# The LoRA of v folded into the output projection's rows, most of q's fold put into attention, and the second sequence's layernorm run inside the last D stage

**Profiler page.** One profiled execution on the slowest core, in us unless ns is written; L12 is line 12 of the kernel. 1 busy time (PEld: TensorE's weight loads), 2 busy tenths in 40 slices (PEclk: granted clock), 3 DMA queues, 4 the chain that ended last, 5 costly groups with the idle time before them and its releaser, 6 DMA issues.

```text
span 3228.2 us, 45807 instructions; the slowest of 8 cores (3191.8 to 3228.2 us)
## 1 busy us (share of the span) xinstructions
PE 2844.3 (88%) x15716; PEld 1171.0 (36%) x16007; DVE 1612.6 (50%) x2376; ACT 1517.9 (47%) x1780; POOL 178.9 (6%) x177
## 2 busy tenths in 40 slices
PE   3799978888899999899966899999979899989998
PEld 2332222222344444344432333333324344444443
DVE  5477766774665627425314333333366473461541
ACT  1178867676432414223301488888843142341330
POOL 1000011111301000000000000000030100000000
PEclk9899999899999999899988899999989999999999
DMA  8667766665344453533471000000233435354444
GB/s 217 160 217 231 240 196 225 221 203 189 124 152 168 157 189 110 205 136 144 160 218 59 20 8 8 8 14 1 84 136 128 182 130 197 124 183 144 157 149 165
DMA packets 98156, 464.70 MB, mean 144 GB/s; under 512 B 10256, under 2 KB 10256, under 8 KB 66704
## 3 DMA queue, kind: packets, MB, share of 16 engines
q1 hardware_dynamic: 76096, 385.20, 35.7%
q0 software_dynamic: 21840, 76.56, 7.5%
HBM read 410.86 MB, written 63.44 MB: 147 GB/s over the span
## 4 chain that ended last, share of the span: by engine, by line
PE 71%; DVE 11%; DMA 9%; issue 5%; ACT 2%; DVEq 0%; SPq 0%; POOL 0%; ACTq 0%; POOLq 0%
PE ps_all L978 25%; PE ps_all L1076 14%; PE ps_all L930 7%; PE ps_all L908 6%; PE ps_all L850 6%; PE ps_all L913 5%; PE ps_all L843 4%; DVE dsb L623 3%; PE ps_all L1018 2%; DMA gus<-s_u 2%; DMA xs<-x 2%; DMA wst<-w_ffn 2%; PE ps_all L1054 2%; DMA s_g<-wtq 1%; DMA wts<-w_tr 1%
## 5 line engine op out<-in xcount | busy, mean ns | idle before, releaser
L457 ACT ACTIVATE exps<-ps_all 128x1024 bf16<-128x1024 f32 x1024 | 1000.5, 1021 | 330.4 <-PE ps_all L930 329.1
L978 PE MATMUL ps_all<-gus,xi_fm 128*128 128x512 bf16 x3996 | 933.9, 387 | 57.7 <-DMA gus<-s_u 38.9
L978 PEld LDWEIGHTS ps_all<-gus,xi_fm 128*128 128x128 bf16 x4096 | 398.4, 99 | 512.6 <-issue 89.3
L1076 PE MATMUL ps_all<-ds,hi_fm 128*128 128x512 bf16 x2002 | 459.9, 388 | 16.2 <-DVE hi_fm L804 13.2
L475 ACT ACTIVATE silu<-ps_all,col 128x512 f32<-128x512 f32 x256 | 175.9, 687 | 543.3 <-PE ps_all L978 543.0
L930 PE MATMUL ps_all<-qk 64*128 64x512 bf16 x2048 | 404.5, 391 | 7.9 <-ACT exps L457 4.4
L908 PE MATMUL ps_all<-exps,v_tm 128*64 128x512 bf16 x2048 | 411.3, 398 | 0.0
L913 PE MATMUL ps_all<-exps,oneb 128*64 128x512 bf16 x2048 | 398.8, 386 | 0.0
L693 DVE SCALAR_TENSOR_TENSOR hbuf<-ps_all,col,silu 128x512 bf16<-128x512 f32 x256 | 191.6, 748 | 371.0 <-ACT silu L475 370.6
L850 PE MATMUL ps_all<-xn_fm,wqk 128*128 128x512 bf16 x909 | 279.5, 390 | 91.4 <-DVE qk L567 72.8
L1076 PEld LDWEIGHTS ps_all<-ds,hi_fm 128*128 128x128 bf16 x2048 | 202.4, 100 | 259.4 <-issue 35.3
(11 more groups left out here) (93 smaller groups left out, 1737.0 us busy)
## 6 DMA issues: line engine op xcount, KB each, us to landing
wst<-w_ffn SPq DMA_DIRECT2D x96, 1024.0 KB, 7.8
gus<-s_g SPq DMA_DIRECT2D x64, 1024.0 KB, 6.0
gus<-s_u SPq DMA_DIRECT2D x64, 1024.0 KB, 8.3
ds<-s_d SPq DMA_DIRECT2D x128, 512.0 KB, 4.3
xs<-x SPq DMA_DIRECT2D x32, 512.0 KB, 7.7
xr<-x SPq DMA_DIRECT2D x32, 512.0 KB, 4.5
s_x<-xr POOLq DMA_DIRECT2D x32, 512.0 KB, 3.7
rl<-s_x SPq DMA_DIRECT2D x32, 512.0 KB, 4.6
```

Of the source, the lines that this page charges most:

```text
L457: mark(e.activation(exps[:, n % 4, :, :], PS[:, 2 * (n % 2):2 * (n % 2) + 2, :], AF.Exp, scale=ASCALE), "ex", s, n)
L978: m = e.matmul(PS[:, 2 * (n % 2) + u, :], xi_fm[:, g % 2, cc, k * 128:(k + 1) * 128], gus[:, fw % 2, u, cc * 512:(cc + 1) * 512], start=cc ...
L1076: m = e.matmul(PS[:, (4 if hh == 0 else 0) + k, :], src[:, fi, k * 128:(k + 1) * 128], ds[:, c % 4, x, :], start=fi == 0, stop=fi == 31)
```

**Starting point.**

| | us |
|---|---|
| median of 3 runs | 3297.47 (3222.9 to 3360.31) |
| the profiled execution | 3230.13 |
| its span, slowest core | 3228.2 |
| TensorE matmul busy | 2844.3 (88%) |
| VectorE busy | 1612.6 (50%) |
| ScalarE busy | 1517.9 (47%) |
| chain that ended last | TensorE 71%, VectorE 11%, DMA 9%, issue 5% |

**Computes.**

```python
# per sequence: N=2048 rows, C=1024, 16 heads of 64, LoRA rank 16
h = layernorm(x)
q, k, v = heads(h @ w_qkv + b_qkv)
q = q + (q @ a_q) @ b_q * 2
v = v + (v @ a_v) @ b_v * 2
attn = softmax(q @ k.T / 8)
x = x + rows(attn @ v) @ w_proj + b_proj
h = layernorm(x)
# bitlinear: rows rounded to 8 bits, weights to three values
x = x + bitlinear(silu(bitlinear(h, w_gate)) * bitlinear(h, w_up), w_down)   # inner width 4096
```

**Modification.** Three things are rearranged. First, the LoRA of v is no longer added to w_v: attention is linear in v, so the same matrix (Dp) is multiplied into the rows of w_proj, and w_v is loaded as it is, once per sequence. Second, only blocks 0 and 1 of w_q are folded ahead of attention; the other six, and the eight row blocks of w_proj, are folded in windows 1 to 21 of the first attention. Each is done in two halves through PSUM bank 7, which the q and k groups use, with VectorE's addition just behind the eviction of such a group; the group that follows starts a step later. Third, the second sequence's row loads, statistics, normalization and transposes are interleaved with the 16 chunks of the first sequence's last D stage, and only the v projection and the first q and k come behind it. The lag of the v projection in the first sequence becomes 6, and its first q and k groups are interleaved with the layernorm.

```diff
-LAG = (8, 1)
+LAG = 6
+
+
+FOLD = {4 * j + 1: ("q", j + 2) for j in range(6)}
+FOLD |= {4 * (j // 2) + 2 + j % 2: ("p", j) for j in range(8)}
...
+            if s + 1 < BL:
+                e.wait_ge(*at("gu", s, NG - 1, 31))
+                landed(e.dma_start(out=bvb[:], in_=BVB), "bvb_in", s + 1)
+                e.wait_ge(*at("xtr", s, KT - 1))
+                e.wait_ge(*at("xi", s, KT - 1))
+                x_load(e, s + 1, 0)
+                x_load(e, s + 1, 1)
             for m in range(16):
                 down(e, s, NG - 1, m)
+                if s + 1 < BL and m >= 2:
+                    x_load(e, s + 1, m)
...
+    def f_load(e, kind, j):
+
+        if kind == "q" and j == 1:
+            dst = wfs["p"]
+        else:
+            dst = wfs[kind]
+            if (kind, j) == ("q", 2):
+                e.wait_ge(*at("fold", "q", 0, 1))
+            elif (kind, j) == ("p", 0):
+                e.wait_ge(*at("fold", "q", 1, 1))
+            elif j > 0:
+                e.wait_ge(*at("fold", kind, j - 1, 1))
+        landed(e.dma_start(out=dst[:], in_=WN[kind][j]), "wf_p" if dst is wfs["p"] else "wf_q", kind, j)
...
+                if g == 1 and s + 1 < BL:
+                    e.wait_ge(*at("gu", s, NG - 1, 31))
+                    v_load(e, s + 1)
...
-            lag = LAG[s > 0]
-            stats(0)
-            stats(1)
-            xnorm(0)
-            for i in range(KT):
-                if s == 0:
-                    b = i
-                    e.wait_ge(*at("fmm", b))
-                    e.wait_ge(*at(f"wf{b % 2}", b))
-                    if b < 8:
-                        dst = wv[:, :, b * 128:(b + 1) * 128]
-                    else:
-                        dst = wqs[:, b % 2, :].rearrange("p (a b) -> p a b", a=CC)
-                        if b >= 10:
-                            e.wait_ge(*at(f"sq{b % 2}", b - 10))
-                    mark(e.tensor_tensor(dst, PS[:, 6:8, :].rearrange("p a (b c) -> p (a b) c", b=4),
-                                         wfs[:, b % 2, :].rearrange("p (a b) -> p a b", a=CC), ALU.add),
-                         "fold", b)
-                if i + 1 < KT:
-                    xnorm(i + 1)
-                if i >= lag:
-                    vevict(i - lag)
-                if i + 2 < KT:
-                    stats(i + 2)
-                if s > 0 and i % 4 == 0 and i > 0:
-                    qk_evict(0, i // 4 - 1, 6)
-                    qk_evict(0, 4 + i // 4 - 1, 7)
-            for i in range(KT - lag, KT):
-                vevict(i)
-            for w in range(NQW) if s == 0 else (3,):
-                qk_evict(0, w, 6)
-                qk_evict(0, 4 + w, 7)
...
+            def fold(j):
+
+                src = wfs["q"] if j == 0 else wfs["p"]
+                e.wait_ge(*at("fmm", "q", j, 1))
+                e.wait_ge(*at("wf_q" if j == 0 else "wf_p", "q", j))
+                mark(e.tensor_tensor(wqk[:, j, 0, :], PS[:, 6:8, :].rearrange("p a b -> p (a b)"), src[:],
+                                     ALU.add), "fold", "q", j, 1)
+
+            def fold_round(w, rnd):
+                kind, j = FOLD[w]
+                hs_ = slice(rnd * 512, (rnd + 1) * 512)
+                dst = wqk[:, j % 2, 0, hs_] if kind == "q" else wp[:, j, hs_]
+                e.wait_ge(*at("fmm", kind, j, rnd))
+                e.wait_ge(*at("wf_" + kind, kind, j))
+                mark(e.tensor_tensor(dst, PS[:, 7, :], wfs[kind][:, hs_], ALU.add), "fold", kind, j, rnd)
+
+            def qk0_evict(w):
+                qk_evict(0, w, 2)
+                qk_evict(0, 4 + w, 3)
+
+            if s == 0:
+                stats(e, s, 0)
+                stats(e, s, 1)
+                xnorm(e, s, 0)
+                for i in range(KT):
+                    if i in (1, 2):
+                        fold(i - 1)
+                    if i + 1 < KT:
+                        xnorm(e, s, i + 1)
+                    if i >= LAG:
+                        vevict(i - LAG)
+                    if i + 2 < KT:
+                        stats(e, s, i + 2)
+                    if i % 4 == 0 and i > 0:
+                        qk0_evict(i // 4 - 1)
+                qk0_evict(3)
+                for i in range(KT - LAG, KT):
+                    vevict(i)
+            else:
+                for i in range(KT):
+                    vevict(i)
+                    if i >= 12:
+                        qk0_evict(i - 12)
...
                     if kt == 0:
-                        if s == 0 and w == 0:
-                            e.wait_ge(*at("sb_st", 0))
                         if qw > 0 and j + 1 < NP:
                             qk_evict(j + 1, 2 * qw - 1, 7)
                         elif qw == 0 and j > 0:
                             qk_evict(j, 7, 7)
                         if s == 0 and w == TERN_W0:
                             wmean()
+                        if s == 0 and w in FOLD:
+                            fold_round(w, 0)
                         norm_den(w - 1)
                         norm_out(w - 1)
                     if kt == 8 and j + 1 < NP:
                         qk_evict(j + 1, 2 * qw, 7)
+                        if s == 0 and w in FOLD:
+                            fold_round(w, 1)
...
-            for hh in range(2):
-                for k in range(GT):
-                    d_evict(e, s, NG - 1, hh, k)
+            if s + 1 < BL:
+
+                stats(e, s + 1, 0)
+                stats(e, s + 1, 1)
+                xnorm(e, s + 1, 0)
+            for i in range(1, KT):
+                if s + 1 < BL:
+                    xnorm(e, s + 1, i)
+                    if i + 1 < KT:
+                        stats(e, s + 1, i + 1)
+                if i == 7:
+                    for k in range(GT):
+                        d_evict(e, s, NG - 1, 0, k)
+            for k in range(GT):
+                d_evict(e, s, NG - 1, 1, k)
+
+    def stats(e, s, i):
+        p = i % 2
...
-            lag = LAG[s > 0]
-            for i in range(KT):
-                e.wait_ge(*at("xn", s, i))
-                if i >= 2:
-                    e.wait_ge(*at("xcp", s, i - 2))
-                elif s > 0:
-                    e.wait_ge(*at("out", s - 1, NG - 1, 0, GT - 1))
-                for cc in range(CC):
-                    m = e.transpose(PSB[:, 4 + i % 2, cc * 128:(cc + 1) * 128],
-                                    xn[:, i % 2, cc * 128:(cc + 1) * 128], eyeb[:])
-                mark(m, "tr", s, i)
-                if s == 0:
-                    b = i
-                    e.wait_ge(*at(f"wt{b % 2}", b))
-                    if b > 0:
-                        e.wait_ge(*at("fold", b - 1))
-                    else:
-                        e.wait_ge(*at("setup", "bq"))
-                    for cc in range(CC):
-                        m = e.matmul(PS[:, 6 + cc // 4, (cc % 4) * 128:(cc % 4 + 1) * 128],
-                                     wts[:, b % 2, cc * 128:(cc + 1) * 128], Dv[:] if b < 8 else Dq[:],
-                                     start=True, stop=True)
-                    mark(m, "fmm", b)
-                if i >= lag:
-                    vproj(i - lag)
-                if s > 0 and i % 4 == 0 and i > 0:
-                    qk0(i // 4 - 1)
-            for i in range(KT - lag, KT):
-                vproj(i)
-            for w in range(NQW) if s == 0 else (3,):
-                qk0(w)
+            if s == 0:
+                for i in range(KT):
+                    rows1_t(e, s, i)
+                    if i in (1, 2):
+                        j = i - 1
+                        e.wait_ge(*at(f"wt{j}", j))
+                        e.wait_ge(*(at("fold", "q", 0, 1) if j else at("setup", "bq")))
+                        for cc in range(CC):
+                            m = e.matmul(PS[:, 6 + cc // 4, (cc % 4) * 128:(cc % 4 + 1) * 128],
+                                         wts[:, j, cc * 128:(cc + 1) * 128], Dq[:], start=True, stop=True)
+                        mark(m, "fmm", "q", j, 1)
+                    if i == LAG:
+                        e.wait_ge(*at("fold", "q", 1, 1))
+                    if i >= LAG:
+                        vproj(i - LAG)
+                    if i % 4 == 0 and i > 0:
+                        qk0(i // 4 - 1)
+                qk0(3)
+                for i in range(KT - LAG, KT):
+                    vproj(i)
+            else:
+                for i in range(KT):
+                    vproj(i)
+                    if i >= 12:
+                        qk0(i - 12)
+
+            def fold_mm(w, rnd):
+
+                kind, j = FOLD[w]
+                if kind == "q":
+                    e.wait_ge(*at(f"wt{j % 2}", j))
+                    for x in range(4):
+                        cc = 4 * rnd + x
+                        m = e.matmul(PS[:, 7, x * 128:(x + 1) * 128], wts[:, j % 2, cc * 128:(cc + 1) * 128],
+                                     Dq[:], start=True, stop=True)
+                else:
```

(127 more changed lines are left out.)

167 lines of the change are left out of this document (72 added, 95 removed).

**After the run.** Change in run time: -2.8%.

The kernel after takes 0.972 of the time of before, with a 95% interval of 0.9647 to 0.9793: 3124.9 and 3132.21 us against 3214.5 and 3222.9 us. In the other executions, and on cores 0 to 3 in the profile of the kernel after, one die ran at a lower granted clock, so neither the medians of all executions, 3252.95 us after and 3260.18 us before, nor those cores measure the change.

The account below looks back on a forecast made before the run. The prediction took TensorE to be held by a chain ahead of it, not its own work. Start 45 plus seam 60 minus attention 16 gave 89 us; from a fast level near 3230 us it put 3145 us, range 3090 to 3230.

Parts of the forecast that it names:

- The start, forecast 45 us: Stretch before the first sequence's attention: the first exponential moves from 173.3 us to near 128 us, 45 us earlier.
- 40 + 41 + 20.7 + 14 + 8: Start: 40 us for seven tiles and wv, 10 tiles at 4.1, six projections at 3.45, 14 q and k, 8 low clock.
- 40 us until v's projection can begin: Start: an estimated 40 us for the first seven tiles and wv.
- 8 us for a low clock: Start: 8 us added for a low granted clock before attention begins.
- the wait for the normalized rows: Start: transposes idle behind the normalized rows, 36.9 us of the 62 us of idle time named.
- The seam, forecast 60 us net: Between the sequences: layernorm under the last D stage removes 64 us idle and 13 to 19 us low clock, leaving 60.
- 15 us of waits: Inside D: about 15 us given back, since a pair of row tiles needs two loads, statistics and a normalization.
- The price in attention, forecast 16 us: First sequence's attention: 7 us of TensorE folds and 28 VectorE additions behind an eviction, charged 16 us in all.
- The way to the other side: VectorE's queue stalls every window's qk group, row loads stall D's weight loads: 3320 us; chance of slower 0.04.

**Why the total was right and the reason for the largest term wrong.**

The forecast was 89 us of gain and 3145 us. The measured ratio, 0.972, is 90 us of the 3219 us of before, and the kernel took 3125 and 3132 us. The parts did not all come as they were priced.

**Main cause.** Most of the gain is at the seam of the two sequences (from the last D matmul of the first to the first exponential of the second), and most of that comes from an order of two operations on ScalarE, not from running the layernorm inside the D stage. Before, ScalarE had to compute the deviation of row tile i+2 ahead of copying the transposes of tile i out of PSUM. In the tile looked at it sat 6.26 us on statistics that were not there yet, because VectorE computes them behind the eviction of the previous tile's v projection. TensorE's v projection, which needed the copy, stood idle 56.8 us in all and ran at a lower granted clock (mean 0.79 over the seam). The kernel before with only this order turned took 0.9815 of its time (0.9794 to 0.9836), and its seam 107.4 us instead of 165.3. The kernel after with the layernorm put back behind the D stage, but the new order kept, took 3124.87 us in its profiled execution, the same as the kernel after (one execution, without an interval); with the old order as well it took 3192.15 us. D stages and seam together were 670.1 us before, 599.7 us after, 601.8 us without the overlap and 656.8 us without overlap and new order. So of the 70.4 us, 55.0 come with the order, 2.1 with the overlap, and 13.3 with something else in the kernel after that no run isolates. The overlap takes 19.9 us off the seam and puts 17.8 us on the D stages.

In the tile looked at the finished transposes waited from about 1711.7 to 1714.15 us for a copy that stood in line behind the deviation. The Trainium skill, "Perfetto Trace Analysis", section "Tensor Engine Instruction (MATMUL, LD_WEIGHTS)", says that ScalarE and VectorE take their instructions strictly first in, first out, and this case's trace agrees.

**The start, forecast 45 us.** 42.3 us were measured, with attention beginning at 129.2 us where 128 was forecast. This is closer than its terms were: they add up to 40 + 41 + 20.7 + 14 + 8 = 123.7 us and not to 128. The first of them, 40 us until v's projection can begin, was too short: it began at 55.5 us on core 4, and the forecast's 40 us and its 8 us for a low clock make 48. The wait for the normalized rows, which the prediction counted among the idle time, did not go either (36.9 us before, 37.5 after); what went was the wait for the transposed weights. Fewer bytes ahead of attention are the larger part. The kernel before with 14 of the 16 blocks not loaded (10.5 MB), and every fold product and addition kept, began attention at 143.7 instead of 171.5 us.

**The seam, forecast 60 us net.** This is the step that failed in its reason, and 70.4 us were measured. The prediction took the v projection's 56.8 us of idle for the length of the layernorm chain, which overlap would hide. TensorE's wait was put down to ScalarE's copy, and the copy takes 1.0 us; what stood ahead of the copy was never asked. The runs show in its place that ScalarE's order made that idle time: without any overlap, D stages and seam together took 601.8 us with the new order and 656.8 us with the old one. For the D stages 15 us of waits were forecast, and they grew by 18.4 us. That is near by luck in part, since the last D stage shows 10.9 us of waits, and the transposes' own 9.6 us, which the prediction did not name, come on top.

**The price in attention, forecast 16 us.** Undersized and put down to the wrong thing: 24.0 us. The prediction charged additions on VectorE behind an eviction. In windows 0 to 11, where only those are added, 12 windows grew by 5.5 us together. The other 19 us came in windows 12 to 22, and the stores in GpSimd's program made most of them. VectorE's waits for the stores of rounded FFN weights rose there from 22.4 to 41.2 us on core 4 and from 30.1 to 39.7 us in the median of cores 4 to 7, as those stores stood behind a wait for the fold and behind the 2 MB store of the folded w_proj. With the rounded weights' stores issued first, the first attention fell from 709.0 to 698.6 us and the stall moved from window 16 to window 17. With the w_proj store also moved to window 28 it fell to 690.8 us, window 17 from 32.5 to 23.3 us, and the kernel took 0.968 of before (0.9664 to 0.9699).

**Why the sum fitted all the same.** The seam gave 10 us more than forecast, attention took 8 us more and the start gave 3 us less; the errors nearly cancel, which is luck.

**The way to the other side** was a stall of every window by VectorE's queue and of the D stage by the row loads. Neither happened: windows 2 to 11 kept 18.7 to 20.3 us, and the D weights' loads held TensorE for 6.8 us.

**What stays open.** The seam without overlap is 11 to 12 us shorter within the kernel after than within the kernel before, with either order. In the trace the row tiles of the latter land in 18.2 us beside a reload of w_proj and those of the former in 5.2 us, but no run separates this. Nor were the 14.5 us of the start that do not come from those loads divided between fewer folds, the stores of folded weights and w_proj's load that left the start too (some 6 MB), the shorter lag, the earlier q and k, and ScalarE's order, which alone moved the start by 3.3 us in the kernel before.

**What to carry to other kernels.**

When a row says that an engine waits for a short operation on another engine, look at what stands ahead of that operation in its own queue before planning an overlap: here a copy of 1 us, held up behind another operation, set the pace of a 165 us stretch, and moving two lines took 58 us off it. Put the operation that frees the bottleneck ahead of the one that prepares a later tile. When work is moved into a stage that looks half idle, check every queue it goes through, the one that issues stores too: a single 2 MB store ahead of 0.5 MB ones kept a stall of some 10 us alive, in one window or the next, until it was issued 13 windows later.

**What was unexpected of the hardware.**

A store's size is felt by the stores behind it in the same queue. With the rounded weights' stores issued first, 0.5 MB stores issued within 15 us behind the 2 MB one made VectorE wait 14.03 us on core 4. The 2 MB store took 18.2 us to land, two loads of 0.25 MB behind it took 22.2 and 26.7 us, and with only the 2 MB store moved away window 17 fell from 32.5 to 23.3 us. The Trainium skill, "DMA: Bandwidth & Descriptors", section "Queues, rings and completion order", says of the queues of SyncE and ScalarE that descriptors are consumed in ring order on each DMA engine. The landings here agree with the same order in GpSimd's queue: 460.3, 464.8 and 469.8 us for transfers issued at 442.1, 442.6 and 443.2 us.

A lower granted clock came as a cost beside the waits. In the seam of before, with gaps between its groups and a mean granted clock of 0.79, the 256 matmuls of the v projection were busy 77.6 us on core 4. After, where they followed one another without a gap at a mean clock of 0.97, the same matmuls were busy 55.9 us.
